# A four-layer graph network in one kernel: fifteen catch-up slots instead of nine, one branch instead of three, and a split shared between VectorE and ScalarE

**Profile.** How to read it: one execution, slowest core, us unless ns; L and a number is a source line. 1 busy time by engine, 2 the same in 40 slices (tenths; PEclk the granted TensorE clock), 3 DMA queues, 4 the chain that set the end, 5 groups by cost and what they waited for, 6 DMA issues and landing times. The chain is left out here.

```text
span 1983.7 us, 57288 instructions
## 1 busy us (share of the span) xinstructions
PE 1642.6 (83%) x17793; PEld 1353.1 (68%) x17793; DVE 1261.3 (64%) x4369; ACT 1066.3 (54%) x2696; POOL 1111.1 (56%) x1006
## 2 busy tenths in 40 slices
PE   3783899988788888788888788879798689999996
PEld 0672677777677777676767677767496467777774
DVE  7445566756565656565556565656734678899884
ACT  0110677766566666666666666657401146666662
POOL 0577777787778787877788787872000022222220
PEclk8555799989899889898989999999896679999997
DMA  9125544544444444444445444443470089999993
GB/s 96 46 56 115 135 135 128 159 129 129 124 124 130 127 126 125 127 124 130 130 130 131 130 131 130 131 115 108 190 267 19 16 230 261 266 273 275 276 269 90
DMA packets 300954, 289.28 MB, mean 146 GB/s; under 512 B 114801, under 2 KB 253294, under 8 KB 300605
## 3 DMA queue, kind: packets, MB, share of 16 engines
q1 hardware_dynamic: 203311, 157.06, 31.2%
q0 software_dynamic: 73200, 68.11, 14.1%
q10 hardware_dynamic: 24221, 61.31, 10.3%
HBM read 206.00 MB, written 79.40 MB: 144 GB/s over the span
## 5 line engine op out<-in xcount | busy, mean ns | idle before, releaser
L677 POOL DMA_INDIRECT sorted_rows<-rowbuf,posbuf x825 | 1013.4, 1228 | 338.3 <-issue 301.6
L739 ACT ACTIVATE weighted<-one_hots,window 112x125 f32<-112x125 bf16 x1300 | 421.9, 399 | 202.2 <-DVE one_hots L1148 200.6
L1027 PE MATMUL ps_mat<-by_src,weighted 112*125 112x125 f32 x2600 | 384.2, 293 | 130.1 <-ACT by_src L741 122.4
L1027 PEld LDWEIGHTS ps_mat<-by_src,weighted 112*125 112x125 f32 x2600 | 332.0, 200 | 171.6 <-issue 88.9
L1697 POOL DMA_DIRECT2D window<-sorted_rows x150 | 82.6, 550 | 426.2 <-issue 226.6
L1671 ACT ACTIVATE by_src<-src_hot 112x500 f32<-112x500 bf16 x325 | 216.8, 674 | 136.1 <-PE ps_msg_t L1647 97.2
L909 DVE TENSOR_SCALAR_CACHE_REDUCE counts<-ps_mat 128x125 bf16<-128x125 f32 x650 | 161.1, 286 | 175.5 <-ACT mat L724 175.0
L1148 DVE TENSOR_TENSOR one_hots<-iota,keys_now 112x1000 bf16<-112x1000 f16 x325 | 219.5, 675 | 0.4
L741 ACT ACTIVATE by_src<-one_hots 112x500 f32<-112x500 bf16 x325 | 211.2, 650 | 0.0
L1647 PE MATMUL ps_msg_t<-by_src,msg 112*64 112x125 f32 x2600 | 211.2, 283 | 0.0
L1015 PE MATMUL ps_sums<-by_src,window 112*64 112x125 f32 x2600 | 206.2, 276 | 0.0
(11 more groups left out here) (271 smaller groups left out, 2114.3 us busy)
## 6 DMA issues: line engine op xcount, KB each, us to landing
window<-sorted_rows SPq DMA_DIRECT2D x650, 86.6 KB
window<-sorted_rows SPq DMA_DIRECT2D x500, 85.3 KB, 5.8
key_row<-key_rows ACTq DMA_DIRECT2D x77, 336.0 KB, 7.1
ea<-in_edge_attr_dram SPq DMA_DIRECT2D x75, 308.0 KB
count_ring<-counts SPq DMA_DIRECT2D x25, 832.0 KB, 6.8
sorted_rows<-rowbuf,posbuf POOLq DMA_INDIRECT x825
window<-sorted_rows POOLq DMA_DIRECT2D x150, 85.3 KB, 6.0
key_row<-key_rows ACTq DMA_DIRECT2D x26, 448.0 KB, 7.1
```

What stands on the lines that cost most here:

```text
L677: nc.gpsimd.indirect_dma_start(g["rows"], bass.IndirectOffsetOnAxis(ap=posbuf[j][:, t:t + 1], axis=0), rowbuf[j][:, t, :], None).then_inc( ...
L739: nc.scalar.activation(weighted[0:PW, r, e, :], hot[:, r, OF_DST, 0:NP, e], ACT.Copy, scale=window[:, f, i, e // 2, e % 2, EA_W + M_W:EA_W ...
L1027: nc.tensor.matmul(ps_mat[slot3(s)][0:NP, 0, w * NP:(w + 1) * NP], weighted[0:PW, r, 2 * w + j, :], by_src[:, r, 2 * w + j, :], start=j == ...
```

**Starting point.**

| what | value |
|---|---|
| time, median of 3 runs | 1987.02 us (1985.37 to 1999.68) |
| profiled execution | 1985.34 us, span 1983.7 us |
| busy: TensorE / VectorE / ScalarE / GpSimd | 1642.6 / 1261.3 / 1066.3 / 1111.1 us |
| scatters of GpSimd, L677 | 825, mean 1.228 us; in 600 to 700 us 66 of them |
| waits of GpSimd for the positions of a block (L794), 205 to 400 us | 16.5 us in 7 waits, the longest 4.4 us |
| the same, 400 to 1300 us | 7.7 us in 15 waits |
| TensorE busy, granted clock, 300 to 350 us (catch-up) | 45.42 of 50 us, 0.97 |
| the same, 600 to 700 us | 83.71 of 100 us, 0.91 |
| the same, 1900 to 1950 us (messages) | 49.20 of 50 us, 1.00 |
| the same, 1950 to 1984 us (last dense part) | 15.48 of 34 us, 0.69 |
| the sum of x and b2b at the end, L2028 | 1.83 us |

**Reference program.**

```python
h = relu(layernorm(x)); x = x + segment_sum(exp(-edge_weight)[:, None] * h[dst], src)          # layer 0
h = relu(layernorm(x)); x = x + relu((segment_sum(h[src], dst) / max(deg, 1)) @ W + b)         # layer 1
h = relu(layernorm(x)); aggr = segment_sum(edge_attr, src)                                     # layer 2
x = x + relu(concat([h, aggr]) @ W1 + b1) @ W2 + b2
h = relu(layernorm(x)); msg = relu(concat([h[dst], edge_attr]) @ W1a + b1a) @ W1b + b1b        # layer 3
agg = segment_sum(msg, src) / max(count, 1)
x = x + relu(concat([h, agg]) @ W2a + b2a) @ W2b + b2b
```

**Patch.**

1. `CATCH_UP` goes from nine slots with 52 steps (four tiles) to fifteen slots of 5, 5, 5, 5, 6 steps with 78 (six tiles); the loop over tiles begins one turn later.
2. The three branches on the number of rounds become one, behind the stream. All that follows is in a function `layers`, which is built once for each side.
3. `finish` is no block of its own: its parts stand at the end of each engine's program in the block of the last `pass_messages`. TensorE waits there for the last sum of GpSimd (`added`), and the clearing of the semaphores is left out. The sum of x and b2b moves into `after_l1`.
4. In `after_l0` ScalarE makes the two casts of the split, a bank of tiles at a time, between its square root and the seven copies to `agg_m`; VectorE keeps the subtractions. The zeroing of `agg_m` moves from VectorE to GpSimd, and `node_col` moves behind the first subtractions.

```diff
-CATCH_UP = (6, 6, 6, 6, 6, 6, 6, 5, 5)
+CATCH_UP = (5, 5, 5, 5, 6) * 3
...
             keys_again(nc, g, 0)
+            layers(nc, g, rounds)
         with nc.Else():
             nc.all_engine_barrier()
+            layers(nc, g, None)
+
+def layers(nc, g, rounds):
...
             after_l0(nc, g)
-            stream.close()
             neighbour_sums(nc, g)
-        with nc.If(rounds > 1):
+        if rounds is not None:
             with nc.Fori(1, rounds) as rnd:
                 keys_again(nc, g, rnd)
                 pass_by_dst(nc, g)
-            keys_again(nc, g, 0)
-        with nc.Else():
-            nc.all_engine_barrier()
         after_l1(nc, g)
-        pass_messages(nc, g, 0)
-        with nc.If(rounds > 1):
+        if rounds is not None:
             with nc.Fori(1, rounds) as rnd:
                 keys_again(nc, g, rnd)
                 key_rows(nc, g)
                 pass_messages(nc, g, rnd)
-        with nc.Else():
-            nc.all_engine_barrier()
-        finish(nc, g)
+            keys_again(nc, g, 0)
+            key_rows(nc, g)
+        pass_messages(nc, g, 0, True)
...
-    with engine.Fori(3, 12) as mm:
+    with engine.Fori(4, 12) as mm:
...
                 lagged(pe, gather, [(5, scatter)])
+                if last:
+                    pe.wait_ge(added, NT + 1)
+                    last_products(nc, pe, g, end)
...
-        clear(nc, g["filled"] + rows_in + [table_in, freed, gone, compared, cast, gathered, msg_done, staged, added])
+        if not last:
+            clear(nc, g["filled"] + rows_in + [table_in, freed, gone, compared, cast, gathered, msg_done, staged, added])
...
                 square_root(nc, act, g, sqrt_in, sqrt_out, 0, slice(0, NT))
+                act.wait_ge(h_done, 1)
+                for _, t in bank_tiles():
+                    nc.scalar.activation(hs[:, t, 0:D], h[:, t, :], ACT.Copy).then_inc(hi_done, 1)
+                for i, (_, t) in enumerate(bank_tiles()):
+                    act.wait_ge(rest_done, i + 1)
+                    nc.scalar.activation(hs[:, t, D:2 * D], centred[:, t, :], ACT.Copy).then_inc(mid_done, 1)
                 for i, tiles in fours:
                     act.wait_ge(e_times_w, i + 1)
...
-                nc.gpsimd.memset(hs[:, :, 3 * D:3 * D + 1], 1.0)
+                nc.gpsimd.memset(hs[:, :, 3 * D:3 * D + 1], 1.0).then_inc(ones_done, 1)
+                pool.wait_ge(ones_done, 1)
+                alone(pool, g)
+                nc.gpsimd.memset(agg_m[D:128, :, :], 0.0)
...
-                link(nc.vector.tensor_reduce(g["node_col"][:], g["tri"][:], AX.X, ALU.add))
-                link(nc.vector.tensor_scalar(g["node_col"][:], g["node_col"][:], -1.0, float(NP - 1), ALU.mult, ALU.add))
-                nc.vector.memset(agg_m[D:128, :, :], 0.0)
...
-                split3(nc, link, h[:], hs[:, :, 0:D], hs[:, :, D:2 * D], hs[:, :, 2 * D:3 * D], centred[:])
+                dve.sem_inc(h_done, 1)
+                hi, mid, lo = (hs[:, :, a * D:(a + 1) * D] for a in range(3))
+                for i, (_, t) in enumerate(bank_tiles()):
+                    dve.wait_ge(hi_done, i + 1)
+                    nc.vector.tensor_tensor(centred[:, t, :], h[:, t, :], hi[:, t, :], ALU.subtract).then_inc(rest_done, 1)
+                link(nc.vector.tensor_reduce(g["node_col"][:], g["tri"][:], AX.X, ALU.add))
+                for i, (_, t) in enumerate(bank_tiles()):
+                    dve.wait_ge(mid_done, i + 1)
+                    nc.vector.tensor_tensor(lo[:, t, :], centred[:, t, :], mid[:, t, :], ALU.subtract)
+                nc.vector.tensor_scalar(g["node_col"][:], g["node_col"][:], -1.0, float(NP - 1), ALU.mult, ALU.add)
...
                     dve.sem_inc(normed3, 1)
+                nc.vector.tensor_tensor(x[:], x[:], on_nodes(w["b2b"], slice(0, NT)), ALU.add)
...
+def last_products(nc, pe, g, e):
+    fours, n4 = groups(GROUP), len(groups(GROUP))
+    for i in range(n4 + 2):
+        if i < n4:
+            if i >= 2:
+                pe.wait_ge(e["scaled"], i - 1)
+            tiles = fours[i][1]
+            nc.tensor.matmul(e["ps_sum"][i % 2][D:2 * D, 0:len(tiles) * NP], g["joined"][:], g["agg_m"][:, tiles[0]:tiles[-1] + 1, 0:NP],
+                             start=True, stop=True).then_inc(e["summed"], 1)
+        if i >= 2:
+            pe.wait_ge(e["hid_done"], i - 1)
+            by_node(nc, e["ps_out"], e["hidden"], g["w"]["W2b"][D:2 * D, :], fours[i - 2][1], e["made"])
```

More of the change, by code:

```diff
@@ L177, in build, with sb, sem @@
             keys_again(nc, g, 0)
+            layers(nc, g, rounds)
         with nc.Else():
             nc.all_engine_barrier()
-        g["cat2_t"] = sb("cat2_t", [2 * D, N_NODES])
+            layers(nc, g, None)
+def layers(nc, g, rounds):
+    with ExitStack() as ctx:
+        uid = nc.next_id()
+        def sb(name, shape, dt=F32):
+            return ctx.enter_context(nc.sbuf_tensor(f"{name}_{uid}", shape, dt))
+        def sem(name):
+            return ctx.enter_context(nc.semaphore(f"{name}_{uid}"))
+        g["uid"], g["sem"], g["layers_ctx"] = uid, sem, ctx
+        g["cat2_t"], g["cat3_t"] = sb("cat2_t", [2 * D, N_NODES]), sb("cat3_t", [2 * D, N_NODES])
         g["agg_1"] = sb("agg_1", [NP, NT, D])
@@ L185, in build @@
         g["joined"], g["joined_b"] = sb("W1b_times_W2a", [2 * D, D]), sb("b1b_times_W2a", [2 * D, 1])
-        g["inv_in"] = ctx.enter_context(nc.semaphore("inv_in"))
+        g["inv_in"] = sem("inv_in")
         with ExitStack() as held:
-            g["count_ring"] = [held.enter_context(nc.sbuf_tensor(f"count_ring{i}", [PE_COLS, NW, PE_COLS], BF16)) for i in range(HELD)]
-            g["count_in"] = [ctx.enter_context(nc.semaphore(f"count_in{i}")) for i in range(HELD)]
+            g["count_ring"] = [held.enter_context(nc.sbuf_tensor(f"count_ring{i}_{uid}", [PE_COLS, NW, PE_COLS], BF16)) for i in range(HELD)]
+            g["count_in"] = [sem(f"count_in{i}") for i in range(HELD)]
             after_l0(nc, g)
-            stream.close()
             neighbour_sums(nc, g)
-        with nc.If(rounds > 1):
+        if rounds is not None:
             with nc.Fori(1, rounds) as rnd:
@@ L1332, in neighbour_sums @@
     with ExitStack() as ctx:
[L1333 to L1336, removed]
+        ps_sum = [ctx.enter_context(nc.psum_tensor(f"ps_near{i}_{g['uid']}", [PE_COLS, 512], F32)) for i in range(n_out)]
+        summed, emptied = (g["sem"](n) for n in ("near_summed", "near_emptied"))
+        chain = g["sem"]("near_chain")
+        k = key_tiles(nc, g, ctx, g["layers_ctx"])
         with nc.Block() as block:
@@ L1554, in load_messages, with pass_messages @@
                                  ).then_inc(filled[w // 2], 16)
-def pass_messages(nc, g, rnd):
+def pass_messages(nc, g, rnd, last=False):
     uid = nc.next_id()
@@ L1587, in seventh @@
             return AHEAD if n == NG - 1 else n % AHEAD
+        end = end_tiles(nc, g, ctx, uid, ps_p) if last else None
         def gathered_p(n):
@@ L1595, in _ @@
                 load_messages(sp, g, f"msg{uid}", rnd, window, table, filled, freed, table_in, by_pool)
+                if last:
+                    store_out(sp, g, end)
             @block.vector
@@ L1619, in _ @@
                 lagged(dve, make, [(3, top)])
+                if last:
+                    scale_and_add(nc, dve, g, end)
             @block.tensor
@@ L1684, in _ @@
                     act.wait_ge(rows_in[i], 16 * NT + 16)
+                if last:
+                    last_relu(nc, act, g, end)
             @block.gpsimd
@@ L1734, in banks @@
 def banks(nc, ctx, name, n, shape, dt=F32):
-    return [ctx.enter_context(nc.psum_tensor(f"{name}{i}", shape, dt)) for i in range(n)]
+    uid = nc.next_id()
+    return [ctx.enter_context(nc.psum_tensor(f"{name}{i}_{uid}", shape, dt)) for i in range(n)]
 def turn_group(nc, g, bank, src, width, tiles):
@@ L1773, in after_l0 @@
         ps_edge, ps_init = banks(nc, ctx, "l0_edge", 2, [2 * D, 512]), banks(nc, ctx, "l0_init", 2, [D, 512])
+        h_done, hi_done, rest_done, mid_done, ones_done = (g["sem"](n) for n in ("l0_h_done", "hi_done", "rest_done", "mid_done", "ones_done"))
         sums_out, chain, sqrt_in, sqrt_out, e_folded, e_copied, e_times_w, e_emptied = (
-            g["ctx"].enter_context(nc.semaphore(n)) for n in (
+            g["sem"](n) for n in (
                 "l0_sums_out", "l0_chain", "l0_sqrt_in", "l0_sqrt_out", "e_folded", "e_copied", "e_times_w", "e_emptied"))
@@ L1840, in after_l1 @@
     agg, cnt, inv = g["agg_1"], g["cnt_dst"], g["stat"]
-    g["cat3_t"] = g["sb"]("cat3_t", [2 * D, N_NODES])
     h_t = g["cat3_t"][0:D, :]
@@ L1845, in sb @@
         def sb(name, shape, dt=F32):
-            return ctx.enter_context(nc.sbuf_tensor(name, shape, dt))
+            return ctx.enter_context(nc.sbuf_tensor(f"{name}_{g['uid']}", shape, dt))
         feat = sb("mean1_t", [2 * D, N_NODES])
@@ L1857, in after_l1 @@
         ps_out = banks(nc, ctx, "n_out", 4, [NP, BANK, D])
```

(39 more changed lines are left out.)

**Forecast.** GpSimd's scatters were taken to limit the stream's steady part, TensorE the old catch-up. Terms of minus 8.5, plus 4.3, minus 4.1, minus 10.7 and plus 1.5 summed to minus 17.5 us from about 1986: 1968.5 us, between 1961 and 1978.

**Effect.** Change in run time: -1.0%.

The changed kernel takes 1966.74 us (median of 5 runs, 1960.96 to 1975.88) against 1987.02 us before (5 runs, 1978.91 to 1999.68): ratio 0.9899, 95% interval 0.9869 to 0.9928. The profiled executions took 1960.96 and 1985.34 us, with spans of 1959.3 and 1983.7 us. Single executions of one kernel differ by about 20 us, so stages are compared in the traces, and the total by the ratios.

The account below looks back on a forecast made before the run.

Parts of the forecast that it names:

- The main cause: the catch-up: Stream's start: TensorE limits at six steps a block, 19.2 us; GpSimd waits 16.5 us; the gain is GpSimd's lost time.
- The step that was mis-sized: Catch-up: slots of 5.2 steps take about 17.0 us, fifteen 256 us against some 267; part of waits stays: minus 8.5 us.
- The end of layer 0: ScalarE's casts precede its copies to agg_m, so TensorE's last five groups begin later; stage ends near 1443 us: plus 4.3 us.
- The branches: Behind neighbour sums, 4.65 us becomes 0.55: minus 4.1 us; before the end, 9.3 us go almost wholly, within minus 10.7.
- TensorE's clock at the end: Last dense part: a TensorE that stays warm without the gap gives about 1.5 us more, within minus 10.7 us.
- The moved sum with b2b: Dense part: the moved sum delays VectorE, plus 1.5 us.
- The way to the slower side: Catch-up: if window loads set a slot's 19.2 us, 21 us more, kernel near 1998 us; slower by over 1%: 0.04.

**Why the prediction was right, and which of its terms was off.**

The forecast was 1968.5 us, 1961 to 1978, and the kernel took 1966.74 us: minus 20.3 us by the medians, where minus 17.5 had been added up. In the two traces the difference is minus 24.4 us. That the medians come so near to the sum is in part luck: with the same instructions the messages took 358.4 to 372.0 us and the last dense part 21.7 to 25.2 us from execution to execution.

**The main cause: the catch-up.** The kernel became faster mainly because GpSimd waits less in the catch-up, the start of the first stage (the stream), in which each slot has one block of edges, scattered by GpSimd, beside some steps of TensorE. The forecast held that GpSimd's 825 scatters set the length of this stage, that TensorE is the limit only while it works off six steps beside each block, and that the gain is the time which GpSimd loses there. Undoing the fifteen slots alone, in the changed kernel, brought the ratio from 0.9899 back to 0.9967, that is 13.5 us of 1987; the two intervals (0.9869 to 0.9928 and 0.9945 to 0.9989) don't meet. In the traces GpSimd's waits for positions (205 to 400 us), the end of its last scatter and the end of the stream move together:

| kernel | waits, us | last scatter ends | stream ends |
|---|---|---|---|
| before, nine slots | 16.5 | 1352.3 | 1409.3 |
| changed, nine slots put back | 22.5 | 1352.7 | 1409.9 |
| changed, three slots | 36.6 | 1365.6 | 1421.3 |
| changed, fifteen slots | 6.2 | 1337.5 | 1394.2 |
| fifteen slots, split on VectorE | 8.4 | 1340.5 | 1397.9 |
| fifteen slots, end in its own block | 4.6 | 1339.1 | 1397.2 |
| changed, 21 slots | 4.6 | 1335.3 | 1393.9 |

The stream ends 56 to 59 us behind the last scatter in all of them: the tail of two tiles shifts with GpSimd and gives nothing back. Waits and end agree only as far as the scatters themselves do: with the nine slots put back GpSimd waited 6.0 us more than before, but its last scatter ended only 0.4 us later, as the scatters took 4.8 us less in all (1008.6 against 1013.4 us).

**The step that was mis-sized.** The forecast gave this term minus 8.5 us: fifteen blocks in 256 us (a slot of 17.0 us against 19.2) instead of 267, so 11 us, less some waits that would stay. The stream ended 15.2 us earlier in the two profiled executions, and 13.2 us as the mean of the three kernels with fifteen slots against the two with nine. The fifteen blocks themselves, from the tenth on, took 267.5 us before and 257.4 us in the changed kernel, 268.5 with the nine slots put back, and 257.2 and 256.4 in the two other kernels with fifteen slots. So the 11 us were nearly right, and taking the waits that stay off them once more was the error: a slot of 17.0 us is already longer than the 16.7 us which the scatters of a block need. Of GpSimd's waits there, net of the 0.30 us in front of any scatter, 9.4 of 14.4 us went. Another 4.5 us of the 15.2 came behind these fifteen blocks, where the forecast had put nothing. Some 3 us of that are waits between 400 and 1300 us that went (7.7 to 4.0 us in total); the 825 scatters also took 2.9 us less in all (1013.4 to 1010.5 us of busy time), which vary from execution to execution between 1007.7 and 1013.4 us. Why fewer waits were left there stays open.

**The end of layer 0: right.** Forecast plus 4.3 us, because ScalarE's casts for the split of h stand ahead of its copies to `agg_m` and hold back TensorE's last five groups of products; measured plus 4.0 us, and these groups waited 8.22 us instead of 2.41. With the split back on VectorE the stage took 24.6 us instead of 28.7. VectorE's own part did get shorter, 7.4 to 5.0 us, but it no longer set the stage's end: VectorE stood idle for 7.23 us there.

**The branches: right.** Behind the neighbour sums 4.65 us became 0.33, forecast minus 4.1 us. From GpSimd's last sum to the end of the span 32.7 us became 21.7, forecast minus 10.7, measured minus 11.0. With the end in a block of its own behind the clearing of the semaphores, but without a branch, 4.2 of the 9.3 us between that sum and the first product came back; the other 5.1 were the branch. At the one branch that stayed, behind the stream, 5.4 us pass as before, although it now jumps over a much longer body. So a far jump costs no more here.

**TensorE's clock at the end: right in part.** Beyond the gap the forecast had about 1.5 us from a TensorE that keeps its higher clock; from the first product to the end of the span 23.0 us became 21.2. The first six products took 2.95 us, at a granted clock of 1.00 (2.4 GHz), instead of 5.23 us at 0.50 (1.2 GHz). TensorE had stood idle 10.21 us before them in the old kernel, and 1.01 us in the changed one. In two of the five executions with the changed end the clock fell to 0.50 while TensorE still had work, and from the first product on these took 24.5 and 24.7 us, more than before; the other three took 21.2. So this gain is not there in every execution. It also contains the sum of x and b2b, 1.83 us of VectorE, which no longer stands at the end; how the 1.8 us divide was not measured. The Trainium skill ("TensorE: Matmul & The Clock Gate", section "Part 1: The HAM clock gate") has the array's clock at 1.2 GHz by default and 2.4 GHz while it is busy. The six products agree with this; the two executions in which the clock fell under work do not, and there the measurement decides.

**The moved sum with b2b: right.** Forecast plus 1.5 us, measured plus 1.5 us: in the dense parts of layers 1 and 2 a product of TensorE waits 2.31 us for VectorE instead of 0.59. Five other executions of the dense part with the sum there took 87.3 to 87.7 us, against 86.0 before.

**The way to the slower side did not come, but the loads had a part.** If loads of windows (the sorted rows that the steps read back) had set the length of a slot, fifteen slots of 19.2 us would have cost 21 us more; the fifteen blocks took 17.2 us each. Still, the forecast put the 19.2 us down to TensorE's six steps alone, and that step was incomplete. In the kernel before, the three shortest slots of six steps, with a wait of VectorE for a window of at most 0.9 us, took 17.6 to 17.8 us. The two longest took 21.3 and 20.9 us; VectorE waited 3.8 and 5.2 us for a window in them, and GpSimd's two longest waits stand right behind:

```profile
264.01 1.19 POOL L677 DMA_INDIRECT sorted_rows<-rowbuf,posbuf  x1 [4.12 <-DVE posbuf L794]
...
339.13 1.19 POOL L677 DMA_INDIRECT sorted_rows<-rowbuf,posbuf  x1 [4.43 <-DVE posbuf L794]
```

VectorE's waits for windows, 205 to 400 us, in the kernel before and in the changed one (us in total, times, longest us):

```profile
DVE keys_now L890 <- DMA window<-sorted_rows: 19.6, 6, 5.2
```

```profile
DVE keys_now L902 <- DMA window<-sorted_rows: 20.8, 5, 6.9
```

These did not get shorter. But waits of 6.2 and 6.9 us for a window now stand ahead of waits of GpSimd of only 2.0 and 2.3 us. So lighter slots seem to leave time in which a late window is made up for. That is not shown by itself: steps in a slot and tiles opened in it, whose windows are loaded, change in the same proportion in all these kernels, at 13 steps a tile. With 21 slots GpSimd finished 2.2 us earlier, but the stream ended only 0.3 us earlier, less than executions differ.

Two things were not tried: ScalarE's copies to agg_m ahead of its casts, and both slot lengths in one catch-up.

**What to carry to other kernels.**

Where two streams of work are interleaved, find the engine that limits the steady part, and see whether the start-up makes it wait: its lost time there is the gain. Spreading the backlog over more slots, each near that engine's own period, brought it here (17.2 us a block beside 16.7). Before work is handed to a less busy engine, look at what already stands in that engine's queue and who waits for it: here 2.4 us less on VectorE cost 4 us at the stage's end. A block boundary costs little beside a branch or a clearing of semaphores (here 0.3 to 0.6 us, against 4.3 and 5.1 us for a branch and 4.2 us for a clearing with its barrier and boundary), so a last stage is well put at the end of the programs of the block before it.

**What the runs showed beyond that.**

The last dense part runs the same instructions in all kernels that keep the changed end, but takes 21.7 us in three executions and 25.0 and 25.2 in two. In the longer ones TensorE's clock fell in the middle of it, in the others only with its last products or behind them. The busy time of each engine in this stretch, in the changed kernel and in the one with 21 slots (stretch, its length, then PE, PEld, DVE, ACT and POOL busy, mean granted clock, DMA share, GB/s):

```profile
1937.62:1959.30 21.68, 12.68 (x64) 7.30 (x64) 10.68 (x18) 4.53 (x7) 0.44 (x1) 0.87 0.17 38
```

```profile
1947.72:1972.70 24.98, 18.03 (x64) 10.94 (x64) 10.76 (x18) 4.64 (x7) 0.44 (x1) 0.64 0.15 32
```

In the second the same product of the end takes 1.05 us and, one group later, 1.92 us:

```profile
1952.66 1.05 PE L2091 MATMUL ps_p<-agg_m,W1b_times_W2a 128*64 128x500 f32 x2
...
1954.65 1.92 PE L2091 MATMUL ps_p<-agg_m,W1b_times_W2a 128*64 128x500 f32 x2
```

Up to that point the two executions were alike: in the 6.43 us from the first product on TensorE was busy 5.94 us in both, at a granted clock of 1.00. Then one went on at 1.00 to its last product and the other at 0.50 to its end; what set them apart these traces do not show. The forecast's 1.5 us for a TensorE at the higher clock are thus not to be had in every execution. The messages too vary, from 358.4 to 372.0 us in the six traces with the same instructions, which is enough to make most of the spread between executions.
